# Local attention: four TensorE products with diagonal masks pick each head's rows, and the last normalisation is done in place

**Trace summary.** How to read it: one execution, slowest core, us unless ns; L and a number is a source line. 1 busy time by engine, 2 the same in 40 slices (tenths; PEclk the granted TensorE clock), 3 DMA queues, 4 the chain that set the end, 5 groups by cost and what they waited for, 6 DMA issues and landing times.

```text
span 1034.9 us, 23308 instructions
## 1 busy us (share of the span) xinstructions
PE 894.4 (86%) x10103; PEld 610.6 (59%) x10135; DVE 613.7 (59%) x1335; ACT 392.2 (38%) x725; POOL 78.0 (8%) x167
## 2 busy tenths in 40 slices
PE   3879888999998986889778797799999989678995
PEld 2654635777776465367556363477777746543864
DVE  4696845666655266734669885456666433757245
ACT  2642225565551213042355322455555210410531
POOL 2021100000000010000112101000000000000011
PEclk9995999999999998588999898999999969975989
DMA  9000000000000000000010000000000000000000
GB/s 221 3 4 2 1 0 1 2 1 1 2 2 1 1 1 1 1 3 3 14 35 5 1 2 1 0 1 1 2 1 2 2 1 1 1 1 1 4 2 21
DMA packets 14554, 8.93 MB, mean 9 GB/s; under 512 B 5817, under 2 KB 13782, under 8 KB 14454
## 3 DMA queue, kind: packets, MB, share of 16 engines
q1 hardware_dynamic: 14006, 7.40, 2.8%
q10 hardware_dynamic: 256, 0.05, 0.0%
q0 software_dynamic: 192, 0.01, 0.0%
HBM read 6.41 MB, written 1.05 MB: 7 GB/s over the span
## 4 chain that ended last, share of the span: by engine, by line
PE 72%; DVE 17%; ACT 5%; issue 3%; DMA 1%; POOL 1%; SPq 0%; DVEq 0%; ACTq 0%
PE PS L520 57%; PE PS L734 10%; DVE mx L1606 3%; PE PS L606 2%; DVE bn L1365 2%; ACT arena_q L1231 1%; DVE mx L1422 1%; DVE arena_w L1427 1%; DVE x_tm L1375 1%; PE PS L541 1%; ACT arena_w L1142 1%; POOL rstd L453 1%; ACT arena_q L1080 1%; DMA arena_w<-in_table_sel 1%; DVE y L1382 1%
## 5 line engine op out<-in xcount | busy, mean ns | idle before, releaser
L520 PE MATMUL PS<-arena_q 128*32 128x64 f32 (+7 forms) x3136 | 235.9, 367 | 20.5 <-ACT arena_q L1080 5.3
L520 PEld LDWEIGHTS PS<-arena_q 128*32 128x32 f32 (+3 forms) x3136 | 132.3, 154 | 80.8 <-issue 29.5
L520 PE MATMUL PS<-arena_w,arena_q 128*64 128x128 f32 (+3 forms) x3200 | 157.9, 263 | 6.9 <-DVE arena_w L1501 1.8
L1080 ACT ACTIVATE arena_w<-PS 128x512 f32<-128x512 f32 x180 | 107.9, 600 | 134.7 <-PE PS L734 118.9
L520 PEld LDWEIGHTS PS<-arena_w,arena_q 128*64 128x64 f32 (+3 forms) x3200 | 118.1, 124 | 49.8 <-issue 45.9
L1492 DVE TENSOR_REDUCE mx<-PS 128x2 f32<-128x1332 f32 x64 | 98.9, 1546 | 70.3 <-PE PS L520 70.3
L734 PE MATMUL PS<-table,arena_w 128*128 128x128 f32 (+1 forms) x768 | 113.5, 284 | 5.8 <-ACT arena_w L1080 5.8
L1179 ACT ACTIVATE arena_w<-PS,nb 128x666 f32<-128x666 f32 x128 | 104.1, 814 | 8.1 <-DVE nb L1494 3.9
L734 PEld LDWEIGHTS PS<-table,arena_w 128*128 128x128 f32 (+1 forms) x768 | 82.5, 143 | 29.6 <-issue 16.1
L1080 ACT ACTIVATE arena_q<-PS 128x512 f32<-128x512 f32 (+6 forms) x60 | 41.0, 711 | 151.5 <-PE PS L520 138.6
L451 POOL TENSOR_TENSOR veps<-mv,epsilon 128x4 f32<-128x4 f32 x36 | 7.2, 200 | 796.6 <-DVE mv L1369 771.4
(11 more groups left out here) (248 smaller groups left out, 1225.0 us busy)
## 6 DMA issues: line engine op xcount, KB each, us to landing
x_tm<-in_x SPq DMA_DIRECT2D x4, 256.0 KB, 5.6
c_w<-in_L_ffn_weights SPq DMA_DIRECT2D x2, 512.0 KB, 6.9
out_x<-result SPq DMA_DIRECT2D x4, 256.0 KB, 2.3
table<-in_table SPq DMA_DIRECT2D x1, 834.0 KB, 4.6
arena_w<-in_table SPq DMA_DIRECT2D x1, 576.0 KB, 7.4
b_wkv<-in_L_xattn_Wkv SPq DMA_DIRECT2D x1, 512.0 KB, 6.5
c_tm<-in_ctx SPq DMA_DIRECT2D x4, 77.0 KB
arena_w<-in_L_ffn_W_fc SPq DMA_DIRECT2D x1, 256.0 KB, 5.2
```

The costliest lines, as they stand in the source:

```text
L520: return pe.matmul(out_, lhsT, rhs, start=start, stop=stop, skip_group_check=True)
L1080: return act.activation(dst, src, ACT.Copy)
```

**Timings so far.**

| what | value |
|---|---|
| time, median of 3 runs | 1036.14 us (1034.77 to 1044.74) |
| the profiled execution: time, span | 1036.99 us, 1034.9 us |
| TensorE matmul busy | 894.4 us (86%) |
| VectorE busy | 613.7 us (59%) |
| ScalarE busy | 392.2 us (38%) |
| chain that ended last | TensorE 72%, VectorE 17%, ScalarE 5% |
| granted TensorE clock, mean | 0.916 of full speed |
| picks on VectorE (mask L1438, sums L1443, product L1447) | 8 in all, two streams x two rounds x two turns; the product takes 0.42 us |
| TensorE turns of one stream from one step to the next (chain, starts at 41.06, 45.16, 49.27 us) | 4.1 us apart |
| starts of the TensorE turns of step 7, stream 0 (chain) | 77.41 us in turn 1, 580.06 us in turn 2 |
| stretch of the r = 2 picks, 100 to 110 us | TensorE matmul busy 10.00 of 10.00 us, VectorE 9.79 |

**Computes.**

```python
Q, K, V = (x @ w for w in (wq, wk, wv))             # 16 heads of 8 features
local = _local_window_attn(Q, K, V)                 # blocks of 32 tokens, keys: the block and the one before
...                                                 # softmax over 64 keys, out = einsum('bhnij,bhnjd->bhnid', p, Vw)
rem = softmax(GQ @ GK.T + mask) @ GV                # 8 heads against 64 latents
out = sigmoid(Q.gate_local) * local + sigmoid(Q.gate_remote) * (rem @ r_out_w)
x = _layernorm(x + out @ w_out)
...                                                 # cross attention, experts, attention, cross attention
x = _layernorm(x + _L1_ffn_ref(x, ...))             # the last normalisation, stored to the output
```

**Patch.** The product's 1024 columns are copied from PSUM to SBUF by ScalarE. TensorE then multiplies them by four 128x128 diagonal matrices (the identity times the mask of head h), 256 columns for each head, accumulating in bank 2. VectorE's part is one product, from PSUM, with the inverse row sums. The pick stands one step later than before (v = 7 and 11 for 6 and 10), and the latent values of t = 0 to 2 stand at v = 12 where they began at v = 11. The diagonals are made once by VectorE in the setup. The last normalisation writes into `y`, and the store reads it there.

```diff
+        headdiag = sb("headdiag", [P, 4, P])
-        result = [sb(f"result{s}", [P, NT, D]) for s in range(STREAMS)]
...
-                sp.dma_start(out[b].rearrange(...), result[s][:]).then_inc(stored[s].sem, 16)
+                sp.dma_start(out[b].rearrange(...), y[s][:]).then_inc(stored[s].sem, 16)
...
+                def window_pick(r, s):
+                    pe.wait_ge(r_vc[s].sem, r_vc[s].at(turn, r))
+                    for h in range(4):
+                        heads = picked[s][:, :, h, :].rearrange("p (b m) q -> p m b q", b=2)
+                        m = mm(bank(s, 2)[:, 0:8 * W], headdiag[:, h, :], heads, start=h == 0, stop=h == 3)
+                    m.then_inc(r_pk[s].sem, 1)
...                                              # TensorE, the loop over v
                         if v in (6, 10):
                             window_values(v // 4, s)
-                        if v == 11:
-                            latent_values(0, s)
-                        if v >= 11:
-                            latent_values(v - 10, s)
+                        if v in (7, 11):
+                            window_pick(v // 4, s)
+                        if v == 12:
+                            for t in range(NT - 1):
+                                latent_values(t, s)
+                        if v == 13:
+                            latent_values(NT - 1, s)
...                                              # ScalarE
+                def copy_values(r, s):
+                    act.wait_ge(r_pv[s].sem, r_pv[s].at(turn, r))
+                    copy(picked[s].rearrange("p u h q -> p (u h q)"), bank(s, 2, 2)).then_inc(r_vc[s].sem, 1)
...
                             a_exp(v, s)
+                        if v in (6, 10):
+                            copy_values(v // 4, s)
...                                              # VectorE, the setup
+            dve.tensor_tensor(headdiag[:], ident.unsqueeze(1).to_broadcast([P, 4, P]),
+                              mask4.unsqueeze(2).to_broadcast([P, 4, P]), ALU.mult).then_inc(s_casts, 1)
...                                              # VectorE
                 def pick_heads(r, s):
 
-                    dve.wait_ge(r_pv[s].sem, r_pv[s].at(turn, r))
-                    own(s, dve.tensor_tensor(picked[s], bank(s, 2, 2).rearrange("p (u h q) -> p u h q", h=4, q=W),
-                                             mask4.unsqueeze(1).unsqueeze(3).to_broadcast([P, 8, 4, W]), ALU.mult))
                     part = loc[s][:, (r - 1) * 256:r * 256]
-                    half = part.rearrange("p (m b q) -> p m b q", m=4, b=2)
-                    for b in range(2):
-                        m = dve.tensor_reduce(half[:, :, b, :],
-                                              picked[s][:, 4 * b:4 * b + 4].rearrange("p u h q -> p u q h"), AX, ALU.add)
-                    own(s, m)
+                    dve.wait_ge(r_pk[s].sem, r_pk[s].at(turn, r))
                     dve.wait_ge(r_Rc[s].sem, r_Rc[s].at(turn, r))
-                    dve.tensor_tensor(part, part, Rs[s][:, 0:8 * W], ALU.mult).then_inc(a_loc[s].sem, 1)
+                    dve.tensor_tensor(part, bank(s, 2)[:, 0:8 * W], Rs[s][:, 0:8 * W], ALU.mult).then_inc(a_loc[s].sem, 1)
...
-                        if v in (6, 10):
+                        if v in (7, 11):
                             pick_heads(v // 4, s)
...
-                normalise(9, 0, result[0], y[0], NT)
+                normalise(9, 0, y[0], y[0], NT)
                 residual_f(1)
-                normalise(9, 1, result[1], y[1], NT)
+                normalise(9, 1, y[1], y[1], NT)
```

More of the change, by code:

```diff
@@ L305, in build @@
         stored = signal("stored", 1, 16)
-        vown = signal("vector_own", 75)
+        vown = signal("vector_own", 71)
         var_ready = signal("var_ready", 9)
@@ L324, in build @@
         r_R, r_pv, r_Rc = (signal(f"round_{n}", 3) for n in ("rsum_spread", "values", "rsum_copied"))
+        r_vc, r_pk = (signal(f"round_{n}", 2) for n in ("values_copied", "heads_picked"))
         x_ck, x_pr = signals("x_products", 3, 3)
@@ L417, in stream_out @@
                 b = slice(STREAMS * turn + s, STREAMS * turn + s + 1)
-                sp.dma_start(out[b].rearrange("o (t p) d -> (o p) t d", p=P), result[s][:]).then_inc(stored[s].sem, 16)
+                sp.dma_start(out[b].rearrange("o (t p) d -> (o p) t d", p=P), y[s][:]).then_inc(stored[s].sem, 16)
             for turn in range(TURNS - 1):
@@ L513, in _ @@
             pe.wait_ge(s_setup_act, 5)
-            pe.wait_ge(s_casts, 8)
+            pe.wait_ge(s_casts, 9)
             pe.wait_ge(s_wA, 16 * 8)
@@ L1350, in _ @@
                 dve.memset(mv[s][:], 1.0).then_inc(s_casts, 1)
-            dve.wait_ge(s_casts, 8 + STREAMS)
+            dve.wait_ge(s_casts, 9 + STREAMS)
             dve.wait_ge(s_pool0, 7 + STREAMS)
```

**Outcome.** The edit saved 1.3% of the run time.

| | before | after |
|---|---|---|
| time, median of 4 runs each | 1035.45 us | 1021.72 us |
| ratio, 95% interval | | 0.9866 [0.9825, 0.9908] |
| profiled execution: time, span | 1036.99, 1034.9 us | 1021.32, 1019.2 us |
| TensorE matmul busy | 894.4 us | 888.3 us |
| VectorE busy | 613.7 us | 590.6 us |

A forecast was written before the change was run, and what follows sets the result against it. Window steps were taken as nearly balanced between TensorE and VectorE, with round-1 picks tipping them to VectorE. Terms -4 - 8.6 - 3.6 + 6.6 + 0.5 gave -9 us: 1027 us, range 1019 to 1038.

The forecast's parts named there:

- within 1%: Whole kernel: time within 1% of before, chance 0.54; faster by over 1% had 0.40, slower by over 1% 0.06.
- Round 1, direct part: First attention's window steps: TensorE fills idle time with picks; step 7's turn comes about 2 us earlier each turn, -4 us.
- Round 1, the clock: Steps behind TensorE's wait: long idle time goes, clock stays full; -8.6 us in turn 1, -3.6 us in turn 2.
- The 4.4 us for a plain pair of steps: Window steps behind the wait: 4.4 us a pair at full clock, plus 0.9 for row sums and 2.6 for values.
- Round 2: Round-2 picks: TensorE already busy, extra work nearly all paid; late latent values only move load; +3.3 us a turn, +6.6.
- Setup and in-place result: Setup's extra VectorE operation adds at most 0.7 us; in-place last normalisation is neutral; +0.5 us in the sum.
- The sum: Whole kernel: -4 - 8.6 - 3.6 + 6.6 + 0.5 = -9 us.
- The way to end slower: Clock falls anyway from idle time elsewhere in the loop; all eight picks paid on TensorE, partly at half clock: 1041 us.

**Why the prediction was right, and where a step was off.**

The prediction was 1027 us, in a range of 1019 to 1038 us; the change measured 1021.72 us against 1035.45 us. The likeliest case was put at "within 1%", 0.54; the ratio came out at 0.9866, 1.3% faster, with an interval [0.9825, 0.9908] that just reaches within 1%. Below, an attention stretch is the time of the first attention in one turn, from ScalarE's copy of `xT` to its copy of `cnT`. Point by point:

**The main cause.** The gain comes from the round-1 picks. On VectorE they took 3.6 us each, twice in a row, so VectorE's subtraction of the next step, step 7 of the first stream, came late and TensorE waited 3.71 us. Its granted clock fell to 0.50 of full, 1.2 GHz, within that wait in turn 1 and 1.4 us after it in turn 2, and stayed there for 23.9 us and 10.2 us. With the picks on TensorE that wait is filled, and the clock stays at 1.00 there. A kernel that shows this cause alone left VectorE's picks as they were and gave TensorE three unread products in the wait: the clock stayed full, the two attention stretches fell from 98.2 and 98.2 us to 88.7 and 93.0 us, and the time was 1026.2 us. With only the round-1 picks moved to TensorE, which also spares VectorE, the stretches were 86.8 and 91.4 us: most of what round 1 brings, 9.6 of 11.4 us and 5.2 of 6.8, comes by the clock. The reverse, with only the round-2 picks moved to TensorE, had the half clock again and took 1041.8 us. The Trainium skill, "TensorE: Matmul & The Clock Gate", Part 1, section "What's actually happening", says that the gate goes by how busy the engine has recently been; the wait and the fall to 0.50 agree with that. That it then stayed at 0.50 through windows in which TensorE was recorded busy for 10.00 of 10.00 us does not.

**Round 1, direct part: too large.** The prediction let the turn of step 7 come 2 us earlier in each turn. Counted from the `xT` copy, it started at 56.1 us before and 55.3 after in turn 1, at 61.1 and 60.3 in turn 2: 0.8 us each, so -1.6 us for -4. The two picks, 1.83 us each, fill most of the time that was won.

**Round 1, the clock: right, and under-sized.** The prediction took the steps behind the wait at full clock. Turn 1, three pairs of steps (one step of each stream): 25.3 us before (77.41 to 102.68), forecast 16.7, measured 15.0 (77.24 to 92.22), so -10.3 us for -8.6. Turn 2, two pairs: 13.3 us before, forecast 9.7, measured 8.8 (576.95 to 585.75), so -4.5 for -3.6. The 4.4 us for a plain pair of steps was high: the first one took 3.9 us (77.24 to 81.12).

**Round 2: right.** The prediction let TensorE pay nearly in full for the round-2 picks, +3.3 us a turn. From the end of those pairs to the `cnT` copy, turn 1 went from 16.9 to 20.4 us (+3.5), turn 2 from 23.8 to 26.6 us (+2.8). A pick takes 1.83 us of TensorE, forecast 1.9, and TensorE had no idle time to hide it in. A kernel with round 2 left on VectorE had attention stretches 3.9 and 4.3 us shorter.

**Setup and in-place result: right.** The prediction had at most 0.7 us for the setup and nothing for the result. It was +0.6 us at the first `xT` copy; with only these parts of the change the ratio is 0.9998 [0.9967, 1.003].

**The sum.** In the profiled executions the setup and the two attention stretches give +0.6 -7.6 -2.5 = -9.4 us (rounded), forecast -9. That they meet so closely is luck: the direct part brought 2.4 us less than forecast and the clock 2.6 us more, and the two cancel.

**The step that was missing.** The prediction took the other stages as fixed. They gave -6.2 us more: +4.6 us between the two attentions, -10.8 us behind the second. The work there is the same, apart from where the result is written, and that part alone is worth nothing. What differs is the clock: in the expert stage of turn 2 a window of 30 us averaged 0.72 before and 1.00 after, while the first 60 us of turn 1's cross attention went from 1.00 to 0.94. Outside the attention stretches the profiled execution took 838.5 us before, 136.0 of it at half clock, and 832.8 us after, 125.8 of it at half clock; over the eight kernels profiled here this time runs from 828.8 us with 112.2 us at half clock to 844.8 us with 158.9. And one kernel differs from itself by as much: the changed kernel made 0.4 us later ran from 1016.2 us at a mean clock of 0.943 to 1031.2 us at 0.926. The Trainium skill, same page and section, calls the number of products that run slow after a kernel's start "run-variable"; that the clock falls differently from one execution to the next agrees with these times.

Both parts also move without the change. Between the attentions, the changed kernel made 0.4 us later took 399.6 us, against 404.0 in the changed kernel and 399.4 before: there the +4.6 us was gone. Behind the second attention, the kernel with only the setup operation and the in-place result took 409.7 us against 417.7 before: 8 of the 10.8 us, in a kernel that is no faster by its median. The prediction said nothing of these 6.2 us; without them the time would have come within about 1 us of its 1027.

How much of the 6.2 us belongs to the change stays open. The three versions of it had medians of 1021.7, 1024.9 and 1024.7 us, the latter two with a start 1.4 and 0.4 us later; all are below the 1026 us that -9.4 us alone would give, so some may be kept. The four profiled kernels with the round-2 picks on TensorE took 828.8 to 834.3 us outside the attention stretches, the four with them on VectorE 838.5 to 844.8. With one profiled execution of each, no run tells this order from chance.

**The way to end slower** was that the clock falls anyway, from idle time elsewhere in the loop, while all picks are paid: 1041 us. Behind round 1 it didn't fall in any of the five profiled kernels with TensorE's wait filled; 3.4 us of half clock at the start of turn 2's attention stood in all of them and in the kernel before. The kernel that came close to 1041 us, with 1041.8, was the one that had the round-1 picks on VectorE and paid for those of round 2 on TensorE.

**What to carry to other kernels.**

When two engines are balanced in a loop, look at what a long piece on one does to the clock of the other: here a wait of 3.7 us cost TensorE 10 us by the clock in one of the turns, near three times the wait, and 4.5 us in the other. Move such a piece where its receiver is idle; the same move in round 2, where TensorE was full, cost about 4 us a turn. And since the time of one kernel can spread over 15 us with its clock, compare marks inside the traces and many executions before you credit a change with what untouched stages did.

**What the runs showed of the hardware.**

- Full clock did not come back with work alone at once: in turn 1 of the kernel before TensorE was busy 10.00 of 10.00 us in both windows of 80 to 100 us (the ends of its products are modelled) and stayed at 0.50 for 23.9 us; in turn 2 it came back after 10.2 us, and with the rest of the change alone after 13.7 us in turn 1 and 23.9 in turn 2, for the same work.
- Four fp32 products of 256 columns with 128x128 weights, whose moving operand comes in pieces of 32 columns, took 1.83 us from their start to the start of the next turn at full clock, and were busy for 1.99 us. Three products of 512 plain columns, one and a half times as many columns, were busy for 2.73 us: 1.9 and 1.8 ns a column, so the pieces cost little, if anything.
- In the same loop, the same wait of 3.7 us ended with the clock already at half in turn 1 (it fell 2.6 us into the wait) and still full in turn 2 (it fell 1.4 us after the wait).
